# One decoder layer on one core: zero rows under low-rank factors, a split down product, other queues and a new written order

## The diff under test

1. The tiles `lora_aT` and `lora_b_parts` get 128 rows instead of 64. GpSimd clears both before its list begins, and the copies write only the first 64 rows; the matmuls then read all 128.
2. `down` keeps the products of `y_hi` and waits for `y_hi` alone; the products of `y_lo` become a stage of their own, `dlow`, in the same bank.
3. For the last batch the residual is added by TensorE, as a product of the identity with `x2b` ahead of the tile's first `down` part. VectorE's add falls away there, and the statistics and the norm read PSUM.
4. The loads of the attention weights move from SyncE's queue to ScalarE's, ahead of ScalarE's list.
5. A stage `warm` puts 8, 4 and 3 transposes of the identity, which nothing reads, ahead of `wqT`, `kv:0` and `q:0`.
6. All five lists are written anew.

```diff
 PE_ORDER = """
-xT:0@0 wqT:0@0 wkvT:0@1 q:0.0@0 q:0.1 kv:0@1 xT:1@2 vT:0@1 q:1.0@2 ksel:0@3 qsel:0@4 qsel:1@5 qsel:2@0 qsel:3@1
+warm:0@7 wqT:0@0 wkvT:0@1 xT:0@1 warm:1@7 kv:0@1 xT:1@0 warm:2@7 q:0.0@2 q:0.1 vT:0@3 ksel:0@0 ksel:1@1 q:1.0@4
...
 SP_ORDER = """
-load_up:0 pattern:0 load_dn:0 maxT:0 kv:1 maxT:1 q:1 fetch:1 maxT:2 maxT:3 kv:2 q:2 kv:3 maxT:4 fetch:2 maxT:5
+load_up:0 load_dn:0 pattern:0 maxT:0 kv:1 maxT:1 q:1 fetch:1 kv:2 q:2 maxT:2 maxT:3 fetch:2 maxT:4 maxT:5 maxT:6
...
+    WARM = (8, 4, 3)
...
-        lora_b_parts = sb("lora_b_parts", [LK, F + D], fp32r)
-        lora_aT = sb("lora_aT", [LK, CC + FC, P], fp32r)
+        lora_b_parts = sb("lora_b_parts", [P, F + D], fp32r)
+        lora_aT = sb("lora_aT", [P, CC + FC, P], fp32r)
...
-            "down": lambda n: (sems["down_added"], ST * n[0] + n[1] + 1),
+            "down": lambda n: (sems["down_added"], ST * n[0] + n[1] + 1) if n[0] < B - 1 else (sems["x3_dve"], n[1] + 1),
...
             sp.dma_start(xs[:, 0], x[0].rearrange("(t p) d -> p t d", p=P)).then_inc(ld_x[0], 16)
-            sp.dma_start(wq_nat, wq.rearrange("(c p) d -> p c d", p=P)).then_inc(sems["ld_wq"], 16)
-            sp.dma_start(wkv_nat[0:KV, :], wk).then_inc(sems["ld_wkv"], 16)
-            sp.dma_start(wkv_nat[KV:2 * KV, :], wv).then_inc(sems["ld_wkv"], 16)
...
+            pool.memset(lora_aT[:, :, :].rearrange("p k t -> p (k t)").bitcast(fp32), 0.0).then_inc(sems["lora_zeroed"], 1)
+            pool.memset(lora_b_parts[:, :].bitcast(fp32), 0.0).then_inc(sems["lora_zeroed"], 1)
...
         def _(act):
+            act.dma_start(wq_nat, wq.rearrange("(c p) d -> p c d", p=P)).then_inc(sems["ld_wq"], 16)
+            act.dma_start(wkv_nat[0:KV, :], wk).then_inc(sems["ld_wkv"], 16)
+            act.dma_start(wkv_nat[KV:2 * KV, :], wv).then_inc(sems["ld_wkv"], 16)
...
-                    act.activation(lora_b_parts[:, :], lora_b[0:LK, :], ACT.Copy).then_inc(sems["lora_b_high"], 1)
+                    act.wait_ge(sems["lora_zeroed"], 2)
+                    act.activation(lora_b_parts[0:LK, :], lora_b[0:LK, :], ACT.Copy).then_inc(sems["lora_b_high"], 1)
...
+                if stage == "warm":
+
+                    for k in range(WARM[n]):
+                        turn(bank(lead[stage, n])[:, 0:P], ident[:, :])
...
                 if stage == "down":
                     b, t = n
+                    if b == B - 1 and part == 0:
+                        pe.wait_ge(sems["x2b_ready"], TILES - ST + t + 1)
+                        ps, full_at = claim(stage, n)
+                        pe.matmul(ps[:, 0:D], ident[:, :], x2b[:, (TILES - ST + t) % 4], start=True, stop=False)
+                    pe.wait_ge(sems["y_hi_done"], 2 * (4 * b + part + 1))
+                    ps, full_at = claim(stage, n, part == 0 and b < B - 1)
+                    for f in range(2 * part, 2 * part + 2):
+                        for m, w in enumerate((dn_hi, dn_lo)):
+                            pe.matmul(ps[:, 0:D], y_hi[:, f, t * P:(t + 1) * P], w[:, f, :],
+                                      start=(f, m) == (0, 0) and b < B - 1, stop=False)
+                if stage == "dlow":
+                    b, t = n
                     if b < B - 1:
                         pe.wait_ge(sems["y_lo_done"], 4 * b + part + 1)
                     else:
                         pe.wait_ge(sems["y_lo_last"], part + 1)
-                    ps, full_at = claim(stage, n, part == 0)
+                    ps, full_at = claim("down", n, False)
                     for f in range(2 * part, 2 * part + 2):
-                        for m, (yy, w) in enumerate(((y_hi, dn_hi), (y_hi, dn_lo), (y_lo, dn_hi))):
-                            last = pe.matmul(ps[:, 0:D], yy[:, f, t * P:(t + 1) * P], w[:, f, :],
-                                             start=(f, m) == (0, 0), stop=(f, m) == (FC - 1, 2))
+                        last = pe.matmul(ps[:, 0:D], y_lo[:, f, t * P:(t + 1) * P], dn_hi[:, f, :],
+                                         start=False, stop=f == FC - 1)
                     if part == 3:
                         last.then_inc(full_at, 1)
...
                 if stage == "st3":
-                    dve.wait_ge(sems["down_added"], n + 1)
-                    statistics(pre3[:, n % 2], 2, n)
+                    if n < LAST:
+                        dve.wait_ge(sems["down_added"], n + 1)
+                        statistics(pre3[:, n % 2], 2, n)
+                    else:
+                        statistics(in_bank(dve, "down", divmod(n, ST))[:, 0:D], 2, n)
                 if stage == "ln3":
                     dve.wait_ge(stored[n % ST], 16 * (n // ST))
-                    normalise(x3[:, n % 2], pre3[:, n % 2], sems["x3_dve"], 2, n)
+                    normalise(x3[:, n % 2], in_bank(dve, "down", divmod(n, ST))[:, 0:D], sems["x3_dve"], 2, n)
```

More of the change, by code:

```diff
@@ L14 @@
[L14 to L33, removed]
@@ new lines @@
+up:1.3.0@0 up:1.3.1 cross:4@5 exp:11.2@6 max:13.2@2 pv:5.0@4 pv:5.1 exp:11.3@2 max:13.3@6 max:14.0@0 pv:5.2
+max:14.1@2 pv:5.3 max:14.2@6 exp:12.0@0 down:1.0.0@5 spread:5@4 maxT:13@2 down:1.0.1 exp:12.1@0 max:14.3@6
+max:15.0@2 down:1.0.2 x2T:4@4 down:1.0.3 exp:12.2@0 exp:12.3@6 dlow:1.0.0 dlow:1.0.1 maxT:14@4 dlow:1.0.2 dlow:1.0.3
+max:15.1@0 exp:13.0@2 pv:6.0@4 max:15.2@6 max:15.3@0 exp:13.1@2 down:1.1.0@5 down:1.1.1 exp:13.2@6 exp:13.3@2
+down:1.1.2 down:1.1.3 dlow:1.1.0 dlow:1.1.1 dlow:1.1.2 maxT:15@6 exp:14.0@0 exp:14.1@2 exp:14.2@6 pv:6.1 pv:6.2
@@ L39 @@
+down:3.0.2 down:3.0.3 dlow:3.0.0 down:3.1.0@3 down:3.1.1 dlow:3.0.1 down:3.1.2 dlow:3.0.2 down:3.1.3 dlow:3.0.3
+dlow:3.1.0 dlow:3.1.1 dlow:3.1.2 dlow:3.1.3
 """
 ACT_ORDER = """
-xT:0 wqT:0 wkvT:0 q:0 kv:0 xT:1 mix:0 qmid:0 qexp:0 vT:0 ksel:0 qsel:0 qsel:2 qsel:4 ksel:1 ctxT:0 xwT:0 q:1 qsel:6
-ctxT:1 xq:0 qmid:1 xT:2 xk:0 qexp:1 kv:1 lora_b:0 energy:0 maxT:0 xq:1 q:2 escale:0 maxT:1 xk:1 vT:1 xattnT:0
-loraT:0 loraT:1 loraT:2 exp:0.0 kv:2 exp:0.1 maxT:2 exp:0.2 exp:0.3 exp:1.0 exp:1.1 exp:1.2 exp:1.3 pv:0 xT:3 vT:2
@@ new lines @@
+qmid:1 xk:0 xq:0 vT:1 xT:2 qsel:6 ctxT:1 lora_b:0 energy:0 kv:2 xq:1 escale:0 xT:3 qexp:1 maxT:0 loraT:0 xk:1
+energy:1 q:2 loraT:1 maxT:1 xattnT:0 loraT:2 escale:1 up_w:0 qmid:2 up_w:1 energy:2 xattnT:1 exp:0.0 up_w:2 escale:2
+qexp:2 up_w:3 vT:2 xattnT:2 q:3 exp:0.1 exp:0.2 dn_w:0 exp:0.3 energy:3 maxT:2 qexp:3 dn_w:1 exp:1.0 kv:3 exp:1.1
+qmid:3 dn_w:2 escale:3 dn_w:3 exp:1.2 exp:1.3 maxT:3 vT:3 pv:0 xattnT:3 exp:2.0 exp:2.1 exp:2.2 exp:2.3 exp:3.0
+exp:3.1 maxT:4 exp:3.2 exp:3.3 exp:4.0 maxT:5 pv:1 exp:4.1 exp:4.2 exp:4.3 x1T:0 exp:5.0 maxT:6 exp:5.1 exp:5.2
@@ L66 @@
[L66 to L68 removed]
+kv:0 q:0 qlow:0 sigma:0 mix:0 memrhs:0 qsel:1 qsel:3 q:1 qsel:5 max:0.0 mem:0.0 max:0.1 qsel:7 max:0.2 max:0.3
+energy:0 mem:0.1 max:1.0 erec:0 msplit:0 max:1.1 max:1.2 qlow:1 energy:1 sigma:1 max:1.3 msplit:1 max:2.0 mem:1.0
@@ L307, in build_decoder @@
         for stage, n, part in pe_order:
-            if part == 0:
+            if part == 0 and stage not in ("dlow", "warm"):
                 at = lead[stage, n]
```

96 lines of the change are left out of this document (55 added, 41 removed).

## What the kernel has to compute

```
x = layernorm(x + attention(x))         # 32 query heads of 8, 8 key heads; softmax part and a linear "memory" part, mixed
x = layernorm(x + cross(x, ctx))        # softmax(q k^T) of the context, applied to x
x = layernorm(x + ffn(x))

# ffn, D = 256, H = 1024, R = 16, 4-bit weights with one scale for each 64 columns
w_up   = dequant(w_up_q, w_up_scale).T
y      = relu(x @ w_up + b_up + x @ w_up_lora_a @ w_up_lora_b)
w_down = dequant(w_down_q, w_down_scale).T
out    = y @ w_down + b_down + y @ w_down_lora_a @ w_down_lora_b
```

## The kernel as it stood

| what | value |
|---|---|
| median of 3 runs | 206.54 us |
| profiled execution: its own time | 206.14 us |
| profiled execution: span | 204.4 us |
| TensorE (PE) busy | 188.1 us, 92% of the span |
| VectorE (DVE) busy | 149.5 us, 73% |
| ScalarE (ACT) busy | 137.8 us, 67% |
| GpSimd (POOL) busy | 93.3 us, 46% |
| first matmul starts, last `down` matmul ends | 3.65 us, 199.49 us |

### One profiled run, no edit

The page is one execution under the profiler, slowest core; times in us unless marked ns, Lnnn a source line. Parts: engine busy times, 40 slices in busy tenths (PEclk is TensorE's granted clock), DMA queues, the critical chain, the costliest instruction groups (busy, mean ns, idle before and its releaser), DMA issues.

```text
span 204.4 us, 4258 instructions
## 1 busy us (share of the span) xinstructions
PE 188.1 (92%) x1417; PEld 119.6 (59%) x1418; DVE 149.5 (73%) x278; ACT 137.8 (67%) x263; POOL 93.3 (46%) x167
## 2 busy tenths in 40 slices
PE   2899998989999989999999999999999998999880
PEld 1665564624775324766987244498723345999880
...
GB/s 135 180 134 196 11 198 99 70 166 156 0 76 97 83 177 2 4 134 2 135 88 0 2 5 2 3 27 0 6 1 2 30 0 32 27 0 3 51 0 51
DMA packets 15285, 12.18 MB, mean 60 GB/s; under 512 B 5936, under 2 KB 14368, under 8 KB 14976
## 3 DMA queue, kind: packets, MB, share of 16 engines
...
## 4 chain that ended last, share of the span: by engine, by line
PE 74%; DVE 9%; DMA 5%; issue 5%; ACT 4%; SPq 1%; POOLq 0%; POOL 0%; DVEq 0%; ACTq 0%
PE pair L942 13%; PE pair L992 11%; PE pair L979 9%; PE pair L907 7%; PE pair L929 7%; PE pair L750 6%; PE pair L964 4%; DMA lora_b<-in_L_ffn_w_down_lora_b 4%; DVE maxes L1123 4%; PE pair L780 3%; PE pair L889 3%; PE pair L876 2%; PE pair L814 2%; DVE lora_b L1186 2%; PE pair L856 1%
## 5 line engine op out<-in xcount | busy, mean ns | idle before, releaser
L1123 DVE TENSOR_REDUCE maxes<-pair 128x4 f32<-128x1024 f32 x64 | 76.3, 1218 | 8.2 <-PE pair L907 7.9
L700 ACT ACTIVATE probs<-pair 128x1024 f32<-128x1024 f32 x64 | 63.1, 1025 | 13.5 <-PE pair L929 13.4
L942 PE MATMUL pair<-probs,V 128*32 128x512 f32 x256 | 32.9, 602 | 0.0
L907 PE MATMUL pair<-KT,QT 48*128 48x256 bf16 x256 | 22.8, 271 | 2.2 <-DVE maxes L1123 0.6
L929 PE MATMUL pair<-QT,KT 50*128 50x512 bf16 x128 | 22.9, 381 | 1.1 <-DVE maxes L1123 1.0
L907 PEld LDWEIGHTS pair<-KT,QT 48*128 48x128 bf16 x256 | 10.0, 94 | 19.0 <-issue 16.2
L992 PE MATMUL pair<-dn_hi,y_hi 128*128 128x256 f32 x64 | 19.5, 305 | 1.3 <-DVE y_lo L1189 1.3
L979 PE MATMUL pair<-x_hi,up_hi 128*128 128x256 f32 x64 | 18.4, 287 | 0.5 <-DVE x_lo L1173 0.5
L460 POOL TENSOR_SCALAR rstd<-moments 128x1 f32<-128x1 f32 x24 | 4.7, 195 | 29.6 <-DVE moments L1029 28.8
L992 PE MATMUL pair<-dn_lo,y_hi 128*128 128x256 f32 x64 | 18.1, 282 | 0.0
L992 PE MATMUL pair<-dn_hi,y_lo 128*128 128x256 f32 x64 | 18.0, 282 | 0.0
...
## 6 DMA issues: line engine op xcount, KB each, us to landing
...
```

Of the source, the lines that this page charges most:

```text
L700: act.activation(probs[:, at:at + 2].rearrange("p h c -> p (h c)"), pairs[lead[stage, n] // 2][:, :], ACT.Exp, scale=SCALE)\
L907: last = pe.matmul(pair[:, (hh * 2 + k) * S:(hh * 2 + k + 1) * S], QT[rows, b % QRING, 2 * q + j, 2 * gp + k, t * P:(t + 1) * P], KT[rows, ...
L942: last = pe.matmul(ps[strip:strip + VC, :], V[:, b, kt, 4 * hh + 2 * q + j, :], probs[:, (h % RING) * 4 + 2 * j + hh], start=part == 0, st ...
L1123: dve.tensor_reduce(maxes[:, u % 2, :, j, 2 * gp:2 * gp + 2], pair.rearrange("p (h k t) -> p h k t", h=HH, k=2), X, ALU.max)\
```

## Timing with the edit

New time over old: 0.9875, so faster.

The changed kernel takes 204.64 us (median; the kernel before 206.56). The ratio is 0.9875, 95% interval 0.9848 to 0.9902: 2.6 us faster, where 6.3 were forecast. The direction was right and the time lies inside the range, but the gain is under half of what was worked out. The profiled execution took 204.54 us, of them 202.7 the span. Ratios here are over undisturbed executions alone; where a median and a ratio seem to disagree (the orders with many waits are often disturbed), the ratio counts, and those of changed_with_start_of_before and changed_with_mended_start rest on two executions of six.

A forecast was written before the change was run, and what follows sets the result against it. TensorE was taken as the bound, busy 188.1 of 204.4 us, with three engines nearly full from 25 to 45 us. Terms -1.0 - 3.0 - 0.5 - 1.0 - 0.8 + 0 = -6.3 gave 200.2 us by the median; range 195.5 to 207.

The forecast's parts named there:

- The start: First matmuls and transposes: unread transposes raise TensorE's clock earlier, against a later q:0; -1.0 us, from -2.4 to +1.0.
- I cost them at nothing: Three loads moved to ScalarE's queue: ScalarE has nothing to copy before the first transposes end, after 4 us; no cost.
- the work laid ahead of `qsel:0`: At the start: about 2.4 us more of TensorE's work is done by the time qsel:0 can start, some 15 us.
- Rival 1: At the start: unread transposes don't raise the clock, +1.0 in place of -1.0, 202.2 us; chance 0.19.
- Zero rows: FFN weight building: factors on 128 rows avoid the dear change of shape; full sum 4.0, taken as -3.0, from -4.0 to 0.
- Rival 3: Early stage: ScalarE and VectorE set it, so start, zero rows and loads save nothing; only the end's -1.8, 204.7; chance 0.09.
- Loads: load_dn ahead of pattern on SyncE: ScalarE's wait for lora_b goes; -0.5 us, from -1.4 to 0.
- end: Last batch: y_lo waits go, residual added by TensorE, norm from PSUM; -1.0 us, from -1.6 to +0.3.
- The rest of the order: Other reordering, early stage included: TensorE and ScalarE need not wait if at one pace; 0, from -3 to +5 us.
- 170 to 172 us: TensorE's idle time for avT and x_lo there is filled by cross:5, spread:7 and cross:6; -0.8 us, from -1.3 to 0.
- rival 2: New order also closes waits in the middle, 3 us more, and zero rows give their 4.0; 196.2 us; chance 0.14.
- Rival 4: Early stage: ScalarE falls behind before exp:1.3, which then ends past 70 us; slower, 209.7 us by the median; chance 0.15.

The follow-up runs named there:

- changed_with_start_of_before: Changed kernel with weight loads on SyncE behind x, x turned first, q ahead of kv, no unread transposes; ratio 0.9794 to before.
- changed_with_mended_start: Changed kernel with x turned first on its own bank, only wk and wv on ScalarE's queue, pauses before q:0 filled by unread matmuls; ratio 0.9755 to before.
- all_good_parts_transpose_fill: Kernel before with zero rows, load_dn ahead of pattern, new end, x turned first, wk and wv on ScalarE's queue, start pauses filled by unread transposes; 199.10 us.

## Looking back

### Where the prediction was wrong, and where it was right

- **The start is the step that failed**: -1.0 forecast, bound at +1.0, +2.7 measured. These 3.7 us are as much as the whole forecast is off (6.3 less 2.6); the other misses about cancel. `q:0` was to be issued at about 9.3 and started at 12.23. The sentence that failed in it is that of the three loads, "I cost them at nothing": it looked at what stands on ScalarE behind them and not at when they land. Moving them to another queue also moved up everything behind them on SyncE, and `wv` landed 1.1 us later (6.48; issued at 2.36 and 3.0 us on the way before). The queue makes 2.1 us of it under the old order. In the changed kernel it makes 2.7 by the ratios, of which the traces give 1.0 to the loads and 1.26 to the fall of the clock. What is left of the new start under the old order (x behind the weights, kv ahead of q, the unread transposes, not separated) costs 0.6, interval 0 to 1.2, where a gain of 1.0 was forecast. It was also wrong to count the work laid ahead of `qsel:0` as a gain.
- **Rival 1** had the right sign for kv (1.69, not 0.86) with the wrong mechanism. The Trainium skill, TensorE: Matmul & The Clock Gate, Part 4, says that a transpose does not count as a busy TensorE in the way that a matmul does; the all_good_parts_transpose_fill run disagrees (q at 1.97 for eight). The transposes did raise the rate in the changed kernel, at 11.3 us, behind work without a pause from 7.84 on.
- **Zero rows**: -3.0 forecast, -3.0 and -3.4 measured. That the number fits so well is in part luck: the full sum of 4.0 was cut to 3.0 for work hidden behind ScalarE and VectorE, but what was missing from it were the factors behind `max` and `exp`. The two `up_w` steps behind `max`, priced at 0.1 each, gave nothing (0.23 + 1.09 before, 0.43 + 0.90 with zero rows). Rows 4 show a price at a change of row count; that TensorE is drained there, as the prediction reads them, no row shows. Rival 3 (hidden) falls, and with it the reading that padding would change nothing.
- **Loads**: -0.5 forecast, -1.05 measured, 0.6 us in the trace; **end**: -1.0 forecast, -1.7 measured, 1.2 us in the trace. The mechanism is right in both, the size too small by the ratios.
- **The rest of the order**: -0.8 for 170 to 172 us and 0 for the others. By sums: with the loads' queue undone, parts measured alone give -3.0 - 1.05 - 1.7 + 0.6 = -5.15, and the changed kernel so mended measures -5.3. So the order adds about nothing, within some 1.5 us, and its -0.8 isn't seen. With its own start the parts give -3.05 and the kernel -2.6: 0.5 over. Its fall of the clock, 1.26 us in the profiled execution, lies within what these intervals leave open. The 3 us more of rival 2 did not come.
- **Rival 4**: not met, by little: two `probs` tiles end at 67.86, and the last of them is `exp:1.3`, under the 68 named:

```profile
65.92 1.94 ACT L710 ACTIVATE probs<-pair 128x1024 f32<-128x1024 f32 x2 [0.18 <-PE pair L943]
```

The range had no case for a lower clock in the middle: the waits moved to 71 to 76 us were seen by no rival. Why the clock falls behind them in one execution and not in another stays open, between kernels of one order too; unread work in these pauses wasn't tried, since every PSUM bank is held there.
